# Spreading turned softmax blocks: three of sixteen DMAs on ScalarE's queue, rows in two pieces, and another order of work on VectorE and ScalarE

## The chip, the cores and the metric

The kernel runs on one NeuronCore of a Trainium2 chip. The metric is the device time of one execution in microseconds (us). The kernel before took 695.54 us, the median of three runs (694.21 to 695.82). The profiled execution took 694.21 us, and its recorded span is 692.5 us; the 1.7 us between them lie around the span.

## The reference

Eight sequences (B = 8) of 100 queries and eight contexts of 1444 rows, all of width 128, in float32. Two attentions follow one another:

```python
normed = x * rsqrt(mean(x*x) + 1e-6) * norm_w
q, k, v = heads(normed @ wq), heads(ctx @ wk), heads(ctx @ wv)   # 16 heads of 64
attn    = softmax(q @ k.T)                                       # 100 x 1444 for each head
x1      = x + (attn @ v) @ wo
out     = x1 + softmax(x1 @ ctx2.T) @ ctx2                       # ctx2 is the same context
```

The second attention has no projections: its scores are x1 times the context, and its values are the context.

## The kernel before

**Folded weights.** wq and wk are multiplied once into one 128x128 matrix a head, and so are wv and wo. The first attention then works with the raw context as its keys and as its values. 16 heads times 100 queries are 1600 rows for a batch. They are cut into 13 items: twelve of 128 rows and one of 64. The second attention is one more item, LATE, with 100 rows. It runs in the following batch's round. So a batch has 14 steps (`STEPS`), in the order of `ITEMS`, and two neighbouring steps form a group (7 groups a batch).

**A step.** TensorE computes the item's scores (L899 to L901, nine matmuls, each float32 product being split into high and low parts). VectorE takes the negated maximum of each row (L761). ScalarE computes the exponential with the sum (L593). VectorE takes the reciprocal of the sum (`invert`, L792) and writes it beside the 1444 values. GpSimd splits the last 37 columns into high and low parts (`split_tail`, L489 and L491). VectorE then turns the probabilities in 32x32 blocks into `blocks` (`turn_blocks`, L778 for the main part, L782 for the tail, which waits for GpSimd's split).

**Spreading.** A turn in 32x32 blocks does not move data between groups of 32 partitions. For each group of two items, 16 DMAs do that (`spread`, L407): source quadrant a (4) times destination quadrant k (4), 32 partitions each, from `blocks` to `turned_p`. They all stand on SP's queue. Their completion is counted for two pieces: a = 0, 1 is piece 0, and a = 2, 3 is piece 1. `blocks` has two buffers, the low region of `turned_p` three, and the high region two.

**Rounding and the second product.** ScalarE rounds a landed piece into the high region (`round_piece`, L604). GpSimd subtracts that from the low region (`take_remainder`, L500). TensorE multiplies both with the context (`products`, L997 and L999, 18 matmuls in the first half of a group and 17 in the second). Its first half waits for both remainders of the group, and for `o_normed` of the unit before. ScalarE copies half of the result out (`copy_part`, L616), and VectorE multiplies it with the other half (`take_out`, L744; L734, L749 and L752 for the late and the narrow item).

**Order.** Each engine has its own loop over `step` with a fixed order inside, and it runs its queue in that order. The lags say in which step a group's later work stands: `DMA_LAG` 3, `HI_LAG` 5, `LO_LAG` 5, `PV_LAG` 7. In a step the engines do:

- TensorE: scores(step), bank A, products(step), bank B
- VectorE: invert(step-1), maximum(step), bank A, turn_blocks(step-1), take_out, bank B
- ScalarE: round_piece, bank A, exponential(step), copy_part, bank B, and in two steps of a batch `round_ctx`
- GpSimd: split_tail(step-1), in two steps `ctx_lo` (L505), take_remainder, and in one step `stack_tail` (L465 to L474)
- SP: spread, in one step of a batch the load of the next context (L376, L378), in one the store of the output

Banks A and B are turns of one PSUM bank (`ps_m`) for side work: projected queries, the turned context, the output projection.

Of the kernel before, what the change touches and what calls it, by code (L numbers as in the profile page):

```python
# [20 lines left out]
def bass_two_cross_attentions(nc, x, ctx_in, wq, wk, wv, wo, norm_w, out):  # L21
# [21 lines left out]
    NC = len(CHUNKS)  # L43
    TURN_SLOTS = [(0, 4), (4, 4), (8, 3)]

    DMA_LAG, HI_LAG, LO_LAG, PV_LAG = 3, 5, 5, 7
    TOTAL = STEPS * B + 2 * ODD + PV_LAG + 2
    LAST_LATE = STEPS * B + ITEMS.index(LATE)

# [42 lines left out]
        return len([k for k in PIECES if k <= (group, piece)])  # L92

    def landed_value(group, piece):
        same = [k for k in GROUPS if number(k) % 2 == number(group) % 2 and k <= group and tiles(k, piece)]
        return 16 * 8 * len(same)


# [45 lines left out]
    LO_STEPS = [5, 6]  # L144
    CTX0_LO_STEPS = [1, 2]
    STACK_STEP = 4
    LOAD_STEP = 7
    STORE_STEP = 5

    def bank_uses(step, place):  # L150
# [32 lines left out]
    with ExitStack() as stack:  # L183
# [34 lines left out]
        x1_rows = sb("x1_rows", [P, D])  # L218
        late_T = sb("late_T", [P, Q])
        result = sb("result", [P, D])  # L220
        blocks = sb("blocks", [P, 2, 4, 2, SLOTS, QD])


        with ExitStack() as early:
# [129 lines left out]
            at = NC * (step % 2)  # L354
            return ps_s[0:m, at:at + NC, :].rearrange("p b n -> p (b n)")[:, 0:S]

        def move(group, a, k):

            t0, nt = tiles(group, a // 2)
            src = blocks[QD * a:QD * (a + 1), number(group) % 2, k, t0:t0 + nt, :, :]  # L360
            dst = turned_p[QD * k:QD * (k + 1), lo_region(group), 2 * a + t0:2 * a + t0 + nt, :, :]
            return dst.rearrange("p t s j -> p (t s j)").bitcast(F32), src.rearrange("p t s j -> p (t s j)")

        def of_piece(region, group, piece, n):

            t0, nt = tiles(group, piece)
            return turned_p[:, region].rearrange("p (a t) s j -> p a t (s j)", t=2)[
                :, 2 * piece:2 * piece + 2, t0:t0 + nt, 0:n]

        block = stack.enter_context(nc.Block())  # L370

        @block.sync
        def _(sp):
            def load_ctx(b):
                main = ctx_in[b:b + 1, 0:MAIN, :].rearrange("a (p j) d -> p (a j) d", j=FULL)
                sp.dma_start(ctx_raw[:, 0:FULL, :], main).then_inc(ctx_loaded, 16)  # L376
                for k in range(3):
                    sp.dma_start(ctx_raw[k * TW:k * TW + TAIL, FULL, :], ctx_in[b, MAIN:S, :])\  # L378
                        .then_inc(ctx_loaded, 16)

            sp.dma_start(x_rows[0:Q, :, :], x.rearrange("b q d -> q b d")).then_inc(x_loaded, 16)
            for i in range(2):
                half = slice(512 * i, 512 * (i + 1))
                sp.dma_start(wq_sb[:, half], wq[:, half]).then_inc(wq_loaded[i], 16)
                sp.dma_start(wk_sb[:, half], wk[:, half]).then_inc(wk_loaded[i], 16)
                if i == 0:
                    sp.dma_start(norm_col[:, :], norm_w.rearrange("(d a) -> d a", a=1)).then_inc(norm_loaded, 16)
                    sp.wait_ge(consts_begun, 1)
                    load_ctx(0)
            sp.dma_start(wv_sb[:, :], wv).then_inc(wvo_loaded, 16)  # L390
            sp.dma_start(wo_sb[:, :, :], wo.rearrange("(g e) d -> e g d", e=P)).then_inc(wvo_loaded, 16)

            def spread(group):
                b, g = group
                n = number(group)
                sp.wait_ge(block_turned, 2 * upto(STEPS * b + 2 * g + 1))
                if n >= 3:
                    sp.wait_ge(product, last_unit_no(GROUPS[n - 3]))
                elif n == 2:
                    sp.wait_ge(wvo_ready, 4)  # L400
                elif n == 0:
                    sp.wait_ge(wqk_ready, 4)
                    sp.wait_ge(xT_copied, 2)
                for a in range(4):
                    for k in range(4):
                        if tiles(group, a // 2) is not None:
                            sp.dma_start(*move(group, a, k)).then_inc(landed[a // 2][n % 2], 16)  # L407

            for step in range(TOTAL):
                b, s = divmod(step, STEPS)  # L410
                group, half = group_at(step, DMA_LAG)
                if group is not None and half == 0:
                    spread(group)
                if s == LOAD_STEP and b + 1 < B:
                    if b:
                        sp.wait_ge(bank_made, use_no(("ctx", b, NC - 1)))
                    else:
                        sp.wait_ge(ctx0_turned, NC)
                    sp.wait_ge(c_lo_done, 2 * (b + 1))
                    sp.wait_ge(stack_steps, 3 * (b + 1))  # L420
                    load_ctx(b + 1)
                if s == STORE_STEP and b >= 2:
                    sp.wait_ge(bank_read, use_no(("final", b - 2, 0)))
                    sp.dma_start(out[b - 2, :, :], result[0:Q, :]).then_inc(stored, 16)
            sp.wait_ge(bank_read, use_no(("final", B - 1, 0)))
            sp.dma_start(out[B - 1, :, :], result[0:Q, :]).then_inc(stored, 16)
            sp.wait_ge(stored, 16 * B)

        @block.gpsimd
        def _(pool):  # L430
# [63 lines left out]
            def take_remainder(group, piece):  # L494
                if group is None or tiles(group, piece) is None:
                    return
                lo = of_piece(lo_region(group), group, piece, FULL * QD)
                hi = of_piece(hi_region(group), group, piece, FULL * QD)
                pool.wait_ge(rounded, pieces_to(group, piece))
                pool.tensor_tensor(lo, lo.bitcast(F32), hi.bitcast(F32), ALU.subtract).then_inc(remainder, 1)  # L500

# [27 lines left out]
        def _(act):  # L529
# [56 lines left out]
            def exponential(step):  # L586
                item = item_at(step)
                if item is None:
# [5 lines left out]
                               bias=neg_max[0:m, s:s + 1],  # L594
                               accum_out=sums[0:m, s:s + 1]).then_inc(exped, 1)

            def round_piece(group, piece):
                if group is None or tiles(group, piece) is None:
                    return
                n = number(group)  # L600
                act.wait_ge(landed[piece][n % 2], landed_value(group, piece))
                if n >= 2:
                    act.wait_ge(product, last_unit_no(GROUPS[n - 2]))
                act.activation(of_piece(hi_region(group), group, piece, RUN),  # L604
                               of_piece(lo_region(group), group, piece, RUN).bitcast(F32), ACT.Copy)\
                    .then_inc(rounded, 1)

            def round_ctx(b, part):
# [8 lines left out]

            for step in range(TOTAL):
                b, s = divmod(step, STEPS)
                if step == 0:  # L620
                    copy_wqT(1)
                    copy_wkT(1)
                if s == OUT_STEP and b == B:
                    act.wait_ge(bank_read, use_no(("out", B - 1, 0)))
                    act.activation(x1_hi[:, :], x1_T[:, :], ACT.Copy).then_inc(x1_hi_done, 1)
                round_piece(*group_at(step, HI_LAG))
                round_bank(step, "A")
                exponential(step)
                unit = finished_at(step + 1)
                if unit is not None:  # L630
                    copy_part(unit)
                round_bank(step, "B")
                if step == 0:
                    copy_wqk(2)
                    copy_wqk(3)
                if step < 2:
                    round_ctx(0, step)
                if s in SPLIT_STEPS and 1 <= b < B:
# [15 lines left out]
        def _(dve):  # L654
# [74 lines left out]
            def take_out(unit):  # L729
# [9 lines left out]
                if what == "pair":  # L739
                    dve.wait_ge(product_part, dve_count)  # L740
                    r0 = P * ITEMS[2 * g]
                    a_by_t = [v.rearrange("p (a t j) -> p a t j", a=4, t=2)
                              for v in (ps_o[:, 0, 0:2 * P], o_part[:, :])]
                    dve.tensor_tensor(o_norm[:, r0:r0 + 2 * P].rearrange("p (t a j) -> p a t j", a=4, t=2), *a_by_t,  # L744
                                      ALU.mult).then_inc(o_normed, 1)
                else:
                    dve.wait_ge(product_part, dve_count)
# [16 lines left out]
            def turn_blocks(step):  # L764
# [4 lines left out]
                group, t = (b, s // 2), s % 2  # L769
                n = number(group)  # L770
                m = QD * quadrants(item)
                dst = blocks[0:m, n % 2, :, t, :, :].rearrange("p k s j -> p k (s j)")
                if n >= 2:
                    for piece in range(2):
                        if tiles(GROUPS[n - 2], piece) is not None:
# [19 lines left out]

            for step in range(TOTAL):
                b, s = divmod(step, STEPS)
                if step:
                    invert(step - 1)
                maximum(step)  # L800
                read_bank(step, "A")
                if step:
                    turn_blocks(step - 1)
                unit = finished_at(step + 1)
                if unit is not None:
                    take_out(unit)
                read_bank(step, "B")

        @block.tensor
        def _(pe):  # L810
# [148 lines left out]
            def products(step):  # L959
# [15 lines left out]
                    todo.append((dst, c_hi[cp][:, FULL, :], turned_p[:, hi, :, FULL, :]))  # L975
                    rinv = (ps_o[:, 0, 2 * P:4 * P], rinv_ones[:, :], turned_p[:, hi, :, FULL, :])
                else:
                    t, nq = (0, 4) if what == "late" else (1, 2)
                    w = QD * nq
                    both = ps_o[:, 0, 0:2 * w]  # L980

                    own = ps_o[:, 0, 0:w] if hi < lo else ps_o[:, 0, w:2 * w]
                    at, by = min(hi, lo), abs(hi - lo)
                    for j in range(FULL):
                        todo += [(both, c_hi[cp][:, j, :], turned_p[:, at:at + by + 1:by, t:t + 2 * nq:2, j, :]),
                                 (own, c_lo[cp][:, j, :], turned_p[:, hi, t:t + 2 * nq:2, j, :])]
                    todo.append((own, c_hi[cp][:, FULL, :], turned_p[:, hi, t:t + 2 * nq:2, FULL, :]))
                    rinv = (ps_o[:, 0, 2 * w:3 * w], rinv_ones[:, :], turned_p[:, hi, t:t + 2 * nq:2, FULL, :])
                cut = [len(todo) * k // parts for k in range(parts + 1)]
                if part == 0:  # L990
                    pe.wait_ge(remainder, pieces_to(group))
# [70 lines left out]
```

## Time and profile before

| | before |
|---|---|
| median of three runs | 695.54 us |
| profiled execution | 694.21 us |
| its span | 692.5 us |
| TensorE (PE) busy | 594.6 us, 86% |
| VectorE (DVE) busy | 454.7 us, 66% |
| ScalarE (ACT) busy | 395.3 us, 57% |
| GpSimd (POOL) busy | 467.5 us, 68% |
| DMA queue of SP, share of 16 engines | 57.1% |

Busy time does not hold the time that a queue needs to issue DMAs. SP has no busy time at all in this table, and what its queue does is seen only in the chain of waits and in a timeline of SP. A "group" in the tables of the profile is a set of like instructions; it is not the kernel's group of two steps.

### The profile page before, as it was taken

How to read it: one execution, taken by the hardware profiler on the slowest of the kernel's cores; microseconds unless marked ns; L12 is line 12 of the kernel's file. 1: busy time of each engine (PE TensorE's matmuls, PEld its weight loads, DVE VectorE, ACT ScalarE, POOL GpSimd, SP SyncE). 2: the span in 40 equal slices, each digit the busy share in tenths (PEclk: the TensorE clock that was granted, in tenths of full speed). 3: DMA queues.
4: the chain of work that ended last, by engine and by line, in shares of the span. 5: the costliest groups of instructions: out<-in, count | busy, mean ns of one | idle time of the engine just before them, and what ended most of it. 6: DMA issues, size and time to landing. Idle time of an engine off the chain costs nothing.

```text
span 692.5 us, 10637 instructions
## 1 busy us (share of the span) xinstructions
PE 594.6 (86%) x3664; PEld 536.3 (77%) x3664; DVE 454.7 (66%) x633; ACT 395.3 (57%) x505; POOL 467.5 (68%) x536
## 2 busy tenths in 40 slices
PE   5896979899899798998799899998799989985732
PEld 4785869789788698987698788988698879875622
DVE  3586488589677675788668685777758777682220
ACT  4676466567666655676566655667556655663111
POOL 3147575968598667867598668877588668976301
PEclk9999899899999898999999898999889999998875
DMA  6056646676566656675667656665667656665201
GB/s 190 1 118 145 172 114 148 152 178 145 136 150 176 145 127 149 152 174 132 140 149 184 151 126 141 153 172 130 145 142 180 153 123 149 151 155 125 56 17 31
DMA packets 49343, 94.79 MB, mean 137 GB/s; under 512 B 15210, under 2 KB 21258, under 8 KB 49290
## 3 DMA queue, kind: packets, MB, share of 16 engines
q1 hardware_dynamic: 49290, 94.12, 57.1%
q8 instruction: 29, 0.48, 0.3%
q14 instruction: 24, 0.20, 0.1%
HBM read 8.72 MB, written 0.41 MB: 13 GB/s over the span
## 4 chain that ended last, share of the span: by engine, by line
SPq 77%; issue 9%; PE 7%; DVE 4%; DMA 1%; ACT 1%; POOLq 0%; POOL 0%; DVEq 0%
SPq L407 75%; PE ps_o L999 3%; SPq L378 1%; DVE blocks L778 1%; DVE neg_max L761 1%; PE ps_m L937 1%; DMA turned_p<-blocks 1%; DMA x_rows<-in_x_dram 1%; PE ps_s L899 1%; PE ps_s L831 1%; SPq L376 1%; PE ps_s L900 1%; PE ps_s L901 1%; DVE o_norm L752 0%; PE ps_s L856 0%
## 5 line engine op out<-in xcount | busy, mean ns | idle before, releaser
L500 POOL TENSOR_TENSOR turned_p<-turned_p 128x1408 fp32r<-128x1408 f32 (+1 forms) x113 | 348.0, 3080 | 38.1 <-ACT turned_p L604 36.5
L999 PE MATMUL ps_o<-turned_p,c_hi 128*128 128x256 f32 (+2 forms) x1296 | 273.1, 305 | 28.0 <-POOL turned_p L500 19.3
L593 ACT ACTIVATE probs<-ps_s,neg_max 128x1444 f32<-128x1444 f32 (+1 forms) x112 | 164.3, 1467 | 158.6 <-DVE neg_max L761 158.5
L999 PEld LDWEIGHTS ps_o<-turned_p,c_hi 128*128 128x128 f32 x1296 | 226.4, 203 | 31.1 <-POOL turned_p L500 20.9
L778 DVE STREAM_TRANSPOSE blocks<-probs 128x1408 f32<-128x1408 f32 (+1 forms) x112 | 183.3, 1637 | 92.1 <-issue 58.3
L761 DVE TENSOR_REDUCE neg_max<-ps_s 128x1 f32<-128x1444 f32 (+1 forms) x112 | 184.8, 1650 | 63.9 <-PE ps_s L901 63.6
L604 ACT ACTIVATE turned_p<-turned_p 128x1536 fp32r<-128x1536 f32 (+1 forms) x113 | 161.3, 1428 | 81.7 <-DMA turned_p<-blocks 81.6
L999 PE MATMUL ps_o<-turned_p,c_lo 128*128 128x256 f32 (+2 forms) x704 | 199.0, 285 | 0.0
L489 POOL CAST tails<-probs 128x37 fp32r<-128x37 f32 (+1 forms) x224 | 41.2, 217 | 158.8 <-DVE probs L792 158.2
L999 PEld LDWEIGHTS ps_o<-turned_p,c_lo 128*128 128x128 f32 x704 | 145.8, 207 | 0.0
L899 PE MATMUL ps_s<-cT_hi,q_hi 128*128 128x512 f32 (+3 forms) x312 | 126.2, 405 | 2.5 <-ACT wqk L541 1.5
L900 PE MATMUL ps_s<-cT_lo,q_hi 128*128 128x512 f32 (+3 forms) x312 | 121.7, 390 | 0.0
L901 PE MATMUL ps_s<-cT_hi,q_lo 128*128 128x512 f32 (+3 forms) x312 | 121.1, 388 | 0.0
L899 PEld LDWEIGHTS ps_s<-cT_hi,q_hi 128*128 128x128 f32 (+1 forms) x312 | 60.4, 194 | 14.1 <-issue 2.4
L900 PEld LDWEIGHTS ps_s<-cT_lo,q_hi 128*128 128x128 f32 (+1 forms) x312 | 59.8, 192 | 10.7
L901 PEld LDWEIGHTS ps_s<-cT_hi,q_lo 128*128 128x128 f32 (+1 forms) x312 | 59.3, 190 | 11.3
L997 PE MATMUL ps_o<-turned_p,rinv_ones 128*128 128x256 f32 (+1 forms) x56 | 20.4, 365 | 36.6 <-POOL turned_p L500 23.6
L997 PEld LDWEIGHTS ps_o<-turned_p,rinv_ones 128*128 128x128 f32 x56 | 11.2, 199 | 43.5 <-POOL turned_p L500 40.5
L937 PE MATMUL ps_m<-o_norm,wvo 128*128 128x100 f32 x256 | 38.2, 298 | 1.6 <-DVE o_norm L744 1.5
L937 PEld LDWEIGHTS ps_m<-o_norm,wvo 128*128 128x128 f32 x256 | 35.9, 213 | 2.1 <-DVE o_norm L744 2.1
L616 ACT ACTIVATE o_part<-ps_o 128x256 f32<-128x256 f32 (+1 forms) x64 | 22.2, 346 | 25.5 <-PE ps_o L999 25.3
L491 POOL TENSOR_TENSOR tails<-probs,tails 128x37 fp32r<-128x37 f32 (+1 forms) x112 | 29.6, 264 | 9.0
(114 smaller groups left out, 414.9 us busy)
## 6 DMA issues: line engine op xcount, KB each, us to landing
turned_p<-blocks SPq DMA_DIRECT2D x824, 96.0 KB, 2.2
ctx_raw<-in_ctx_dram SPq DMA_DIRECT2D x8, 704.0 KB
turned_p<-blocks SPq DMA_DIRECT2D x80, 48.0 KB, 1.9
wq_sb<-in_L_xattn_wq_dram SPq DMA_DIRECT2D x2, 256.0 KB, 5.4
wk_sb<-in_L_xattn_wk_dram SPq DMA_DIRECT2D x2, 256.0 KB, 5.6
wv_sb<-in_L_xattn_wv_dram SPq DMA_DIRECT2D x1, 512.0 KB, 6.9
wo_sb<-in_L_xattn_wo_dram SPq DMA_DIRECT2D x1, 512.0 KB, 8.0
ctx_raw<-in_ctx_dram SPq DMA_DIRECT2D x24, 18.0 KB
```

The lines of the kernel that those rows point to most:

```text
L407: sp.dma_start(*move(group, a, k)).then_inc(landed[a // 2][n % 2], 16)
L489: pool.tensor_copy(t[0:m, c * TW:(c + 1) * TW].bitcast(F32R), src).then_inc(tail_hi, 1)
L500: pool.tensor_tensor(lo, lo.bitcast(F32), hi.bitcast(F32), ALU.subtract).then_inc(remainder, 1)
L593: act.activation(probs[step % 2][0:m, 0:S], score_tile(step, m), ACT.Exp, bias=neg_max[0:m, s:s + 1], accum_out=sums[0:m, s:s + 1]).then_i ...
L604: act.activation(of_piece(hi_region(group), group, piece, RUN), of_piece(lo_region(group), group, piece, RUN).bitcast(F32), ACT.Copy)\
L761: dve.tensor_reduce(neg_max[0:m, s:s + 1], score_tile(step, m), AX.X, ALU.max, negate=True).then_inc(maxed, 1)
L778: dve.transpose(dst[:, :, 0:FULL * QD], probs[step % 2][0:m, 0:MAIN].rearrange("p (k n) -> p k n", k=4))\
L899: pe.matmul(dst, a_hi, cT_hi[cp][:, c0:c0 + w], start=True, stop=False)
L900: pe.matmul(dst, a_hi, cT_lo[cp][:, c0:c0 + w], start=False, stop=False)
L901: t = pe.matmul(dst, a_lo, cT_hi[cp][:, c0:c0 + w], start=False, stop=True)
L937: t = pe.matmul(ps_m[:, 0, 0:Q], wvo[:, head_cols(h)], o_norm[:, Q * h:Q * (h + 1)], start=(h == 0), stop=(h == H - 1))
L999: t = pe.matmul(*todo[i], start=(i == 0), stop=(i == len(todo) - 1))
```

## The change

Sixteen DMAs a group stay, with the same bytes, but three of them (source quadrant 3, destination quadrants 1 to 3) are issued by ScalarE in the new function `spread_rest`. The tile `blocks` has its dimensions k and t swapped, and `turned_p` orders its eight quadrant tiles by t and then a, where it was a and then t. With that, a DMA of two items moves two runs of 1536 bytes for each partition, where it moved one of 3072, and `take_out` writes without a rearrangement. `HI_LAG` becomes 4, and `round_piece` goes to the end of ScalarE's step. `copy_part` and `take_out` go to the beginning of the next step. `invert` goes behind `maximum`. The load of the next context goes from SP's step 7 to step 9.

```diff
-    DMA_LAG, HI_LAG, LO_LAG, PV_LAG = 3, 5, 5, 7
+    DMA_LAG, HI_LAG, LO_LAG, PV_LAG = 3, 4, 5, 7
-    LOAD_STEP = 7
+    LOAD_STEP = 9
-        blocks = sb("blocks", [P, 2, 4, 2, SLOTS, QD])
+        blocks = sb("blocks", [P, 2, 2, 4, SLOTS, QD])
+        ACT_MOVES = [(3, 1), (3, 2), (3, 3)]
+        def move(group, piece, a, k):
+            n = number(group)
             t0, nt = tiles(group, piece)
+            src = blocks[QD * a:QD * (a + 1), n % 2, t0:t0 + nt, k, :, :]
+            dst = turned_p[QD * k:QD * (k + 1), lo_region(group), :, :, :]\
+                .rearrange("p (t a) s j -> p t a (s j)", t=2)[:, t0:t0 + nt, a, :]
+            return dst.bitcast(F32), src.rearrange("p t s j -> p t (s j)")
...
+                for piece, a, k in MOVES:
+                    if tiles(group, piece) is not None and (a, k) not in ACT_MOVES:
+                        sp.dma_start(*move(group, piece, a, k)).then_inc(landed[piece][n % 2], 16)
...
+            def spread_rest(group, half):
+                if group is None or half == 1 or tiles(group, 1) is None:
+                    return
+                b, g = group
+                n = number(group)
+                act.wait_ge(block_turned, 2 * upto(STEPS * b + 2 * g + 1))
+                if n >= 3:
+                    act.wait_ge(product, last_unit_no(GROUPS[n - 3]))
+                elif n == 2:
+                    act.wait_ge(wvo_ready, 4)
+                for a, k in ACT_MOVES:
+                    act.dma_start(*move(group, 1, a, k)).then_inc(landed[1][n % 2], 16)
...
 # scalar, in a step
+                unit = finished_at(step)
+                if unit is not None:
+                    copy_part(unit)
...
-                round_piece(*group_at(step, HI_LAG))
                 round_bank(step, "A")
                 exponential(step)
-                unit = finished_at(step + 1)
-                if unit is not None:
-                    copy_part(unit)
                 round_bank(step, "B")
...
+                spread_rest(*group_at(step, DMA_LAG))
+                round_piece(*group_at(step, HI_LAG))
...
 # vector, in a step
-                if step:
-                    invert(step - 1)
+                unit = finished_at(step)
+                if unit is not None:
+                    take_out(unit)
                 maximum(step)
                 read_bank(step, "A")
                 if step:
+                    invert(step - 1)
                     turn_blocks(step - 1)
-                unit = finished_at(step + 1)
-                if unit is not None:
-                    take_out(unit)
                 read_bank(step, "B")
```

## Rows read from the trace of the kernel before

**Rows 1.** The page, the chain that ended last, shares of the span by line.

```profile
SPq L407 75%; PE ps_o L999 3%; SPq L378 1%; DVE blocks L778 1%; DVE neg_max L761 1%; PE ps_m L937 1%; DMA turned_p<-blocks 1%; DMA x_rows<-in_x_dram 1%; PE ps_s L899 1%; PE ps_s L831 1%; SPq L376 1%; PE ps_s L900 1%; PE ps_s L901 1%; DVE o_norm L752 0%; PE ps_s L856 0%
```

**Rows 2.** Timeline of SP's queue, merged: start us, us, what, count.

```profile
218.68 0.53 SPq L376 DMA_DIRECT2D ctx_raw<-in_ctx_dram  x1
...
220.56 63.84 SPq L407 DMA_DIRECT2D turned_p<-blocks  x96
284.44 0.51 SPq L424 DMA_DIRECT2D out_dram<-result  x1
285.06 10.05 SPq L407 DMA_DIRECT2D turned_p<-blocks  x16
295.21 0.52 SPq L376 DMA_DIRECT2D ctx_raw<-in_ctx_dram  x1
```

**Rows 3.** The line L407 by itself: duration ns min/median/max, first and last start.

```profile
L407 SPq DMA_DIRECT2D turned_p<-blocks x904: 507/592/2131, 37.7 to 679.8; - x181
```

**Rows 4.** The same for two DMAs of many short runs, L391 and L381.

```profile
L391 SPq DMA_DIRECT2D wo_sb<-in_L_xattn_wo_dram x1: 741/741/741, 5.8 to 5.8; - x1
...
L381 SPq DMA_DIRECT2D x_rows<-in_x_dram x1: 403/403/403, 0.8 to 0.8; - x1
```

**Rows 5.** The waits: us in total, times, longest us.

```profile
POOL tails L489 <- DVE probs L792: 158.2, 84, 17.1
ACT turned_p L604 <- DMA turned_p<-blocks: 81.6, 48, 8.3
...
PEld ps_o L997 <- POOL turned_p L500: 40.5, 22, 6.6
```

**Rows 6.** Timeline of all engines: start us, us, what [idle before, releaser].

```profile
303.79 0.37 ACT L616 ACTIVATE o_part<-ps_o 128x256 f32<-128x256 f32 x1
...
304.45 0.39 DVE L744 TENSOR_TENSOR o_norm<-ps_o,o_part 128x256 f32<-128x256 f32 x1
...
305.81 0.60 PE L856 MATMUL ps_m<-ident,ctx_raw 128*128 128x128 f32 x4
...
306.17 0.37 PE L997 MATMUL ps_o<-turned_p,rinv_ones 128*128 128x256 f32 x1
...
307.59 0.67 DVE L683 TENSOR_TENSOR cT_lo<-ps_m,cT_hi 128x512 fp32r<-128x512 f32 x1
...
308.43 0.40 PE L899 MATMUL ps_s<-cT_hi,q_hi 128*128 128x512 f32 x1
...
310.21 0.35 PE L901 MATMUL ps_s<-cT_hi,q_lo 128*128 128x420 f32 x1
...
311.62 0.12 DVE L792 RECIPROCAL probs<-sums 64x1 f32<-64x1 f32 x1
311.66 1.63 DVE L761 TENSOR_REDUCE neg_max<-ps_s 128x1 f32<-128x1444 f32 x1
...
312.46 3.23 POOL L500 TENSOR_TENSOR turned_p<-turned_p 128x1408 fp32r<-128x1408 f32 x1
...
316.05 0.19 PEld L997 LDWEIGHTS ps_o<-turned_p,rinv_ones 128*128 128x128 f32 x1 [0.65 <-POOL turned_p L500]
```

**Rows 7.** Windows, of L761 alone: us, DVE busy (count), PEclk, DMA share, GB/s.

```profile
83.00:617.00 534.00, 161.63 (x98) 0.95 0.63 149
```

**Rows 8.** Timeline of POOL in a batch's steps 4 to 6.

```profile
424.03 0.29 POOL L465 CAST tail_a<-ctx_raw 128x128 fp32r<-128x128 f32 x1
...
426.23 0.46 POOL L474 TENSOR_TENSOR c_hi<-tail_a,c_hi 128x128 fp32r<-128x128 f32 x1
...
427.31 1.82 POOL L505 TENSOR_TENSOR c_lo<-ctx_raw,c_hi 128x768 fp32r<-128x768 f32 x1
...
433.55 1.58 POOL L505 TENSOR_TENSOR c_lo<-ctx_raw,c_hi 128x640 fp32r<-128x640 f32 x1
```

**Rows 9.** Lines of ACT, shapes kept apart: count | busy us, mean ns | idle before.

```profile
L604 ACT ACTIVATE turned_p<-turned_p 128x1536 fp32r<-128x1536 f32 x103 | 152.9, 1484 | 59.8 <-DMA turned_p<-blocks 59.6
L593 ACT ACTIVATE probs<-ps_s,neg_max 128x1444 f32<-128x1444 f32 x96 | 140.9, 1467 | 142.7 <-DVE neg_max L761 142.6
```

More of the change, by code:

```diff
@@ L94, in landed_value @@
     def landed_value(group, piece):
-        same = [k for k in GROUPS if number(k) % 2 == number(group) % 2 and k <= group and tiles(k, piece)]
+        same = [k for k in PIECES if k[1] == piece and number(k[0]) % 2 == number(group) % 2 and k[0] <= group]
         return 16 * 8 * len(same)
@@ L355, in score_tile @@
             return ps_s[0:m, at:at + NC, :].rearrange("p b n -> p (b n)")[:, 0:S]
[L357 to L364, printed above, removed]
+        MOVES = [(a // 2, a, k) for a in range(4) for k in range(4)]
+        ACT_MOVES = [(3, 1), (3, 2), (3, 3)]
+        def move(group, piece, a, k):
+            n = number(group)
             t0, nt = tiles(group, piece)
-            return turned_p[:, region].rearrange("p (a t) s j -> p a t (s j)", t=2)[
-                :, 2 * piece:2 * piece + 2, t0:t0 + nt, 0:n]
+            src = blocks[QD * a:QD * (a + 1), n % 2, t0:t0 + nt, k, :, :]
+            dst = turned_p[QD * k:QD * (k + 1), lo_region(group), :, :, :]\
+                .rearrange("p (t a) s j -> p t a (s j)", t=2)[:, t0:t0 + nt, a, :]
+            return dst.bitcast(F32), src.rearrange("p t s j -> p t (s j)")
         block = stack.enter_context(nc.Block())
@@ L403, in spread @@
                     sp.wait_ge(xT_copied, 2)
[L404 to L407, printed above, removed]
+                for piece, a, k in MOVES:
+                    if tiles(group, piece) is not None and (a, k) not in ACT_MOVES:
+                        sp.dma_start(*move(group, piece, a, k)).then_inc(landed[piece][n % 2], 16)
             for step in range(TOTAL):
@@ L496, in take_remainder, with part @@
                     return
-                lo = of_piece(lo_region(group), group, piece, FULL * QD)
-                hi = of_piece(hi_region(group), group, piece, FULL * QD)
+                t0, nt = tiles(group, piece)
+                def part(region):
+                    return turned_p[:, region].rearrange("p (t a) s j -> p t a (s j)", t=2)[
+                        :, t0:t0 + nt, 2 * piece:2 * piece + 2, 0:FULL * QD]
+                lo, hi = part(lo_region(group)), part(hi_region(group))
                 pool.wait_ge(rounded, pieces_to(group, piece))
@@ L600, in round_piece, with part @@
                 n = number(group)
+                t0, nt = tiles(group, piece)
+                def part(region):
+                    return turned_p[:, region].rearrange("p (t a) s j -> p t (a s j)", t=2)[
+                        :, t0:t0 + nt, 2 * RUN * piece:2 * RUN * (piece + 1)]
                 act.wait_ge(landed[piece][n % 2], landed_value(group, piece))
@@ L603, in round_piece @@
                     act.wait_ge(product, last_unit_no(GROUPS[n - 2]))
-                act.activation(of_piece(hi_region(group), group, piece, RUN),
-                               of_piece(lo_region(group), group, piece, RUN).bitcast(F32), ACT.Copy)\
+                act.activation(part(hi_region(group)), part(lo_region(group)).bitcast(F32), ACT.Copy)\
                     .then_inc(rounded, 1)
@@ L741, in take_out @@
                     r0 = P * ITEMS[2 * g]
[L742 to L744 removed]
+                    dve.tensor_tensor(o_norm[:, r0:r0 + 2 * P], ps_o[:, 0, 0:2 * P], o_part[:, :],
                                       ALU.mult).then_inc(o_normed, 1)
@@ L771, in turn_blocks @@
                 m = QD * quadrants(item)
-                dst = blocks[0:m, n % 2, :, t, :, :].rearrange("p k s j -> p k (s j)")
+                dst = blocks[0:m, n % 2, t, :, :, :].rearrange("p k s j -> p k (s j)")
                 if n >= 2:
@@ L977, in products @@
                 else:
-                    t, nq = (0, 4) if what == "late" else (1, 2)
+                    t0, nq = (0, 4) if what == "late" else (4, 2)
                     w = QD * nq
@@ L984, in products @@
                     for j in range(FULL):
[L985 to L988, printed above, removed]
+                        todo += [(both, c_hi[cp][:, j, :], turned_p[:, at:at + by + 1:by, t0:t0 + nq, j, :]),
+                                 (own, c_lo[cp][:, j, :], turned_p[:, hi, t0:t0 + nq, j, :])]
+                    todo.append((own, c_hi[cp][:, FULL, :], turned_p[:, hi, t0:t0 + nq, FULL, :]))
+                    rinv = (ps_o[:, 0, 2 * w:3 * w], rinv_ones[:, :], turned_p[:, hi, t0:t0 + nq, FULL, :])
                 cut = [len(todo) * k // parts for k in range(parts + 1)]
```

## The prediction

> **What bounds the kernel now.** I read the chain of waits first. SP's issuing of the spreading DMAs holds 75% of it [rows 1]. The timeline of SP says why: its queue issues without a pause, and the context load returns after 295.21 - 218.68 = 76.5 us, one batch [rows 2]. Inside that time stand 96 + 16 issues of L407 in 63.84 + 10.05 us, so 0.66 us each. An issue takes 0.592 us in the median, and some take up to 2.13 us [rows 3]. The rest is the load, the store and the steps between them, 2.6 us. SP is therefore full, and 76.5 us a batch (5.45 us a step: 534 us for 98 maxima [rows 7]) is its rate. Then I read the waits: ScalarE waits 81.6 us for landed blocks, which are behind SP. But there is a second story. GpSimd waits 158.2 us in 84 places for VectorE's reciprocal, and TensorE 40.5 us in 22 places for GpSimd's remainder [rows 5]. The timeline shows these two as one chain: reciprocal at 311.62, remainder from 312.46 to 315.69, TensorE's product at 316.05 [rows 6].
>
> **SP's relief.** SP issues 13 where it had 16. A batch costs it 91 x 0.66 + 2.6 = 63 us. By itself that would allow 13.5 us less a batch. That holds if an issue keeps its price though a DMA now has two runs for each of 32 partitions. The nearest rows are DMAs of many runs: L381 moves 800 runs of 512 bytes and took 0.403 us, L391 1024 runs and took 0.741 us [rows 4]. I take 0.60, nearest to SP's present 0.592, and keep 0.40 and 0.74 as ends. Even at 0.74 SP needs about 91 x 0.81 + 2.6 = 76 us.
>
> **The moved reciprocal.** This is where I expect the gain to be lost. Now `invert(step-1)` stands ahead of `maximum(step)`. At 311.62 the reciprocal went first, and the maximum of 1.63 us after it [rows 6]. After the change the maximum goes first. GpSimd cannot split the tail, nor start the second piece's remainder queued behind the split, until it is done. In step 2g+6 this remainder releases the group's product in step 2g+7. TensorE issues that product ahead of scores(2g+8), and the maximum of step 2g+8 needs these scores. So a closed loop over two steps arises, which the old order did not have:
> maximum 1.63; reciprocal to the start of the remainder 312.46 - 311.62 = 0.84 (the split is in it); remainder 3.23; hand-over to TensorE, my estimate from the hand-overs between engines in the same rows, 0.1; the first half of the product 308.43 - 306.17 = 2.26; the scores 310.56 - 308.43 = 2.13 [rows 6]. The sum is 10.2 us for two steps, 71.3 us for a batch of seven.
> To that come, in a batch:
> - VectorE's bank A reads, which stand between maximum and reciprocal in 4 or 5 of the 7 even steps: a read takes up to 0.67 [rows 6]. I take 0.5 x 4.5 = 2.2 us (ends 0 and 3.0).
> - The burst of GpSimd in steps 4 to 6. The tail stacking takes 426.69 - 424.03 = 2.7 us, and two `ctx_lo` 1.82 and 1.58 [rows 8]. Counted from the maximum of step 4: its remainder ends at 5.7, the stacking at 8.4, then split 0.66, ctx_lo 1.82, remainder 3.23 (14.1), split 0.66, ctx_lo 1.58, remainder 3.23 give 19.5. A free loop would be there at 10.2 + 5.7 = 15.9. I take 3.6 us (ends 1.5 and 3.6).
> - The group with the late item: its second remainder has half the columns (-1.6), and its product 23 matmuls where 18 took 2.26 (+0.6): -1.0 us.
> - TensorE's clock. Its granted mean was 0.95 in the steady stretch [rows 7], so a tenth of the time was at 1.2 GHz, not 2.4. SP hid that. In the new loop 4.39 us are TensorE's and would double, 14.6 for 10.2; a tenth of 78 us at 30% loss is 2.3 us (ends 1 and 3).
> - The context load two steps later. The rows show issue at 295.21 and first use at 305.81, 10.6 us [rows 2, 6]. After the change the load follows 13 issues behind the turn of step 8, at about 12 us after that step's maximum, and TensorE wants it at 15.5 to 16. At the core's 149 GB/s [rows 7] 704 KB take 4.7 us. I take 0.5 us (ends 0 and 1.3).
>
> The sum is 71.3 + 2.2 + 3.6 - 1.0 + 2.3 + 0.5 = 78.9 us a batch against 76.5: +2.4, for seven steady batches +17 us.
>
> **ScalarE.** Its issues stand behind the exponential of 1.47 us [rows 9]; while this runs, its queue may issue, so of 3 x 0.64 = 1.9 us some 0.4 stay exposed. The order after gives ScalarE and VectorE their own loop: exponential 1.47, rounding 1.48, copy 0.37, `take_out` 0.39, maximum 1.63, exponential 1.47, issues, rounding 1.48 [rows 6, 9]. That is 8.3 us, about 9.5 with the exposed 0.4 and the bank copies. It is under 10.2, so the maximum's wait for `take_out` and the three issues cost nothing while the GpSimd loop covers them; without that cover this loop would be the bound. The bounds of an issue on ScalarE are those of rows 4; that none of it is hidden is the upper end.
>
> **Other edits.** HI_LAG with its new place puts the rounding between the same two exponentials as before: 0. The swapped dimensions leave sizes and counts of every instruction: 0; were the two runs slower on the DMA engines, the cover is that landing is no longer late (SP has 15 us to spare a batch). The head: the first four groups, up to the first products, save at most 12 x 0.64 = 7.7 us of issue; I take -5 (ends -7.7 and 0). The tail: the last group's chain has three issues less on SP, -2 (ends -2 and 0).
>
> **Sum.** 692.5 + 17 - 5 - 2 = 702.5 us of span, with 1.7 around it 704.2. The profiled execution was 1.3 us under the median of the runs, so I say 705.
>
> A rule of the Trainium skill weighs on the side of slower. "Perfetto Trace Analysis", section "DMA Instruction — HWDGE (DVE, Sync)", states that the generator of descriptors is locked for exclusive use while a queue issues, and that it is shared. No row here shows two queues at once. By that rule SP and ScalarE would hold each other up, which is the second rival below; "DMA: Bandwidth & Descriptors", section "Issuing engines are not separate DMA queues", says on the contrary that a second issuing engine saves the sequencer's time, which is the sum above.
>
> **Rivals.**
> 1. The loop holds, but its additions hide in each other: burst 1.5, clock 1, load 0. Then 71.3 + 2.2 + 1.5 - 1.0 + 1 = 75.0 a batch, -1.5 x 7 - 7 = -17: 678 us. For it: steps with idle TensorE come together with the burst. Against it: GpSimd's parts of the burst are in one queue and can't overlap.
> 2. The issues collide. While SP spreads a group (8.3 us) ScalarE issues its three. If they take turns, an issue on ScalarE lasts some 1.3 us, three 3.8, of which 1.5 hide. ScalarE's loop is 8.3 + 2.3 + bank copies 0.9 = 11.5 us, and with the rest 82 us a batch: +5.5 x 7 - 7 = +31, 727 us. It decides from an issue of about 0.95 us on ScalarE. For it: each step's SP issuing covers that moment. Against: no row shows the price.
> 3. Two runs double the issue, 1.18 us: SP would need 91 x 1.25 + 2.6 = 116 us a batch, far over 800 us in all; half of that step, 0.9 us, gives 91 x 0.97 + 2.6 = 91, +14.5 x 7 = 790 us. It decides from 0.8 us an issue. Against it stand both rows 4.
> 4. The change does what it seems to, and SP's relief counts in full: then TensorE is next, with 2 x 4.39 x 7 = 61.5 us a batch, 65 at a clock of 0.95, and some 3 of side work: 68, -8.5 x 7 - 7 = -67, 630 us. Against it: the loop of 10.2 us is made of waits in the code and durations of rows.
>
> **How the numbers follow.** Forecast 0.46 (own range 694 to 716), rival 1 0.20, rival 2 0.18, rival 3 0.07, rival 4 0.09. The predicted time is the forecast's, 705. The range is 674 to 736: it takes in rivals 1 and 2 and leaves out 3 and 4. A change within 0.3% (about 2 us) can't be told from none. Faster: rivals 1 and 4 and a little of the forecast's low end, 0.32. Same: 0.10. Slower: 0.58.
>
> **What would show it.** Right: in the profile after, SP's queue pauses in each group; the waits of TensorE (L997) for GpSimd's L500 grow well over 40.5 us and come in nearly every group; maxima two steps apart stand 10.2 to 11 us apart, and the time from step 4 to step 6 is longer; landed blocks are hardly waited for. Rival 2: DMA issues on ScalarE far over 0.64 us, and a late rounding ahead of a late maximum. Rival 3: SP's median issue over 0.8. Wrong altogether: steady steps under 5.1 us, which the loop forbids, or TensorE waiting for something other than GpSimd.

## The result and the profile after

The kernel after takes 727.94 us (median of four runs, 723.35 to 735.34) against 695.68 us before: a ratio of 1.0446, 95% interval 1.0372 to 1.0522. It is slower by 4.5%. One of the four executions, 735.34 us, belongs to the slower of two states of the chip, so the ratio and the differences below leave it out and take the kernel after at 726.4 us, the mean of the other three. The profiled execution took 722.83 us with a span of 721.1 us. The forecast was 705 us, in the range 674 to 736. The direction and the range were right, and the loop that was named is there. The size was not: 31 us were lost where 9 were forecast, and the measured time lies above the forecast's own range of 694 to 716 us. The experiments below show which terms of the sum are to blame.

The page of the kernel after, the shares of its chain by line:

```profile
POOL turned_p L504 17%; PE ps_o L1019 14%; SPq L406 10%; DVE neg_max L782 6%; DMA ctx_raw<-in_ctx_dram 4%; PE ps_s L919 4%; PE ps_s L921 3%; PE ps_s L920 3%; POOL c_lo L509 3%; DVE blocks L799 2%; POOL tails L488 2%; PE ps_o L1017 2%; POOL tails L490 1%; ACT probs L597 1%; ACT turned_p L627 1%
```

SP's issuing falls from 75% [rows 1] to 10%. In its place stands a mixture: GpSimd's remainder (L504), TensorE's product (L1019) and scores (L919 to L921), VectorE's maximum (L782). These are the members of the loop. A fifth entry was not expected at that size: the load of the context, 4%.

The waits of the kernel after: engine and line, for whom, us in total, times, longest.

```profile
POOL tails L488 <- DVE probs L813: 216.5, 88, 21.8
...
DVE o_norm L765 <- ACT o_part L638: 72.9, 48, 9.3
PEld ps_o L1017 <- POOL turned_p L504: 63.8, 39, 4.9
...
PE ps_m L876 <- DMA ctx_raw<-in_ctx_dram: 25.0, 7, 6.1
```

ScalarE's wait for landed blocks goes from 81.6 us to 12.8. GpSimd's wait for the reciprocal grows from 158.2 to 216.5, TensorE's for the remainder from 40.5 us in 22 places to 63.8 in 39 [rows 5]. Two waits were small before: VectorE's for ScalarE's copy (20.3 us, now 72.9), and TensorE's for the context (0.5 us, now 25.0), once in each of the seven batches that load one.

One turn of the loop in the kernel after, from its timeline: start us, us, what [idle before, releaser].

```profile
385.48 1.66 DVE L782 TENSOR_REDUCE neg_max<-ps_s 128x1 f32<-128x1444 f32 x1 [4.82 <-PE ps_s L921]
...
387.25 0.15 DVE L813 RECIPROCAL probs<-sums 128x1 f32<-128x1 f32 x1
...
388.14 3.20 POOL L504 TENSOR_TENSOR turned_p<-turned_p 128x1408 fp32r<-128x1408 f32 x1
...
391.40 0.39 PE L1017 MATMUL ps_o<-turned_p,rinv_ones 128*128 128x256 f32 x1 [1.84 <-POOL turned_p L504]
...
392.51 1.47 ACT L597 ACTIVATE probs<-ps_s,neg_max 128x1444 f32<-128x1444 f32 x1 [2.13 <-DVE neg_max L782]
392.57 1.34 ACTq L612 DMA_DIRECT2D turned_p<-blocks  x2
...
393.66 0.39 PE L919 MATMUL ps_s<-cT_hi,x_hi 128*100 128x512 f32 x1
...
395.81 1.66 DVE L782 TENSOR_REDUCE neg_max<-ps_s 100x1 f32<-100x1444 f32 x1 [1.53 <-PE ps_s L921]
```

From maximum to maximum two steps later are 10.33 us, against 10.2 by the sum. Maximum and a small bank read 1.77, reciprocal to remainder 0.89, remainder 3.20, hand-over 0.06, product 2.26, scores 2.15. Before, the reciprocal was ahead of the maximum, and the split could start at once [rows 6]. The two lines of ScalarE show something else: its queue issues DMAs at 392.57 while the exponential that began at 392.51 is still running.

### The profile page after: what moved, and what is told of

Same layout as the page of the kernel before. It is cut to its first block, busy times and chain, and to the rows that moved or that the text cites. A ratio compares the mean times of both kernels' runs of the same rounds, so it can differ in the third digit from the quotient of the medians.

```text
span 721.1 us, 10691 instructions
## 1 busy us (share of the span) xinstructions
PE 591.0 (82%) x3664; PEld 528.3 (73%) x3664; DVE 453.3 (63%) x633; ACT 398.4 (55%) x505; POOL 464.6 (64%) x536
## 4 chain that ended last, share of the span: by engine, by line
PE 29%; POOL 26%; DVE 12%; SPq 12%; issue 10%; DMA 5%; ACT 4%; ACTq 1%; POOLq 0%; DVEq 0%
POOL turned_p L504 17%; PE ps_o L1019 14%; SPq L406 10%; DVE neg_max L782 6%; DMA ctx_raw<-in_ctx_dram 4%; PE ps_s L919 4%; PE ps_s L921 3%; PE ps_s L920 3%; POOL c_lo L509 3%; DVE blocks L799 2%; POOL tails L488 2%; PE ps_o L1017 2%; POOL tails L490 1%; ACT probs L597 1%; ACT turned_p L627 1%
## 5 line engine op out<-in xcount | busy, mean ns | idle before, releaser
L504 POOL TENSOR_TENSOR turned_p<-turned_p 128x1408 fp32r<-128x1408 f32 (+1 forms) x113 | 347.4, 3076 | 13.0 <-ACT turned_p L627 13.0
L1019 PE MATMUL ps_o<-turned_p,c_hi 128*128 128x256 f32 (+2 forms) x1296 | 271.1, 304 | 26.8 <-POOL turned_p L504 17.8
L782 DVE TENSOR_REDUCE neg_max<-ps_s 128x1 f32<-128x1444 f32 (+1 forms) x112 | 185.4, 1655 | 103.6 <-PE ps_s L921 103.5
L1019 PEld LDWEIGHTS ps_o<-turned_p,c_hi 128*128 128x128 f32 x1296 | 225.1, 202 | 29.9 <-POOL turned_p L504 18.2
L1019 PE MATMUL ps_o<-turned_p,c_lo 128*128 128x256 f32 (+2 forms) x704 | 197.7, 283 | 0.0
L488 POOL CAST tails<-probs 128x37 fp32r<-128x37 f32 (+1 forms) x224 | 40.9, 215 | 216.5 <-DVE probs L813 216.5
L1019 PEld LDWEIGHTS ps_o<-turned_p,c_lo 128*128 128x128 f32 x704 | 144.6, 205 | 0.0
L919 PE MATMUL ps_s<-cT_hi,q_hi 128*128 128x512 f32 (+3 forms) x312 | 123.9, 397 | 2.0 <-ACT wqk L545 1.5
L920 PE MATMUL ps_s<-cT_lo,q_hi 128*128 128x512 f32 (+3 forms) x312 | 119.8, 384 | 0.0
L921 PE MATMUL ps_s<-cT_hi,q_lo 128*128 128x512 f32 (+3 forms) x312 | 119.6, 383 | 0.0
L919 PEld LDWEIGHTS ps_s<-cT_hi,q_hi 128*128 128x128 f32 (+1 forms) x312 | 58.8, 188 | 13.1 <-issue 1.6
L765 DVE TENSOR_TENSOR o_norm<-ps_o,o_part 128x256 f32<-128x256 f32 x48 | 20.4, 425 | 72.9 <-ACT o_part L638 72.9
L921 PEld LDWEIGHTS ps_s<-cT_hi,q_lo 128*128 128x128 f32 (+1 forms) x312 | 58.1, 186 | 11.0
L920 PEld LDWEIGHTS ps_s<-cT_lo,q_hi 128*128 128x128 f32 (+1 forms) x312 | 58.3, 187 | 10.4
L1017 PEld LDWEIGHTS ps_o<-turned_p,rinv_ones 128*128 128x128 f32 x56 | 11.5, 205 | 64.0 <-POOL turned_p L504 63.8
L957 PE MATMUL ps_m<-o_norm,wvo 128*128 128x100 f32 x256 | 36.0, 286 | 4.0 <-DVE o_norm L765 3.9
L957 PEld LDWEIGHTS ps_m<-o_norm,wvo 128*128 128x128 f32 x256 | 32.7, 199 | 6.6 <-DVE o_norm L765 6.6
```

The lines of the kernel that those rows point to most:

```text
L488: pool.tensor_copy(t[0:m, c * TW:(c + 1) * TW].bitcast(F32R), src).then_inc(tail_hi, 1)
L782: dve.tensor_reduce(neg_max[0:m, s:s + 1], score_tile(step, m), AX.X, ALU.max, negate=True).then_inc(maxed, 1)
L919: pe.matmul(dst, a_hi, cT_hi[cp][:, c0:c0 + w], start=True, stop=False)
L920: pe.matmul(dst, a_hi, cT_lo[cp][:, c0:c0 + w], start=False, stop=False)
L921: t = pe.matmul(dst, a_lo, cT_hi[cp][:, c0:c0 + w], start=False, stop=True)
L957: t = pe.matmul(ps_m[:, 0, 0:Q], wvo[:, head_cols(h)], o_norm[:, Q * h:Q * (h + 1)], start=(h == 0), stop=(h == H - 1))
```

## Experiments

Eleven kernels ran, in three sets, each set with runs of the kernel before on its own chip (medians 695.4, 695.3 and 696.9 us). The kernel after itself was not run again beside them, and its three executions spread over 8 us, so a difference to it is good to a few us. L numbers are those of each kernel.

### Load back in step 7 (kernel after)

```diff
-    LOAD_STEP = 9
+    LOAD_STEP = 7
```

> The kernel after, with the context load back in SP's step 7. Theory (the loop through GpSimd, plus a late load): TensorE's waits for the load, 25.0 us in seven places in the profile after, go, and most of them are time: 703 to 710 us. Rival (the waits for the load lie beside the GpSimd loop, as the prediction's 0.5 us a batch has it): 724 to 728 us.

Measured: 696.67 us, ratio to before 1.0022 (0.9999 to 1.0045). The late load costs 30 us of the 31 that the change loses, once the rest is in place. That is more than the theory's 703 to 710 us allowed. The rival, which was the prediction's own 0.5 us a batch, is out.

### Reciprocal back ahead of the maximum (kernel after)

```diff
                 unit = finished_at(step)
                 if unit is not None:
                     take_out(unit)
+                if step:
+                    invert(step - 1)
                 maximum(step)
                 read_bank(step, "A")
                 if step:
-                    invert(step - 1)
                     turn_blocks(step - 1)
```

> The kernel after, with the reciprocal back ahead of the maximum, everything else as after (load in step 9 too). Theory (the late reciprocal closes the loop that costs): the loop opens, 1.6 us less for two steps where nothing else is late; the load's waits stay, and the loop of ScalarE and VectorE through copy_part and take_out is next at about 9.5 us: 695 to 710 us, TensorE's waits for L504 well under half. Rival (copy_part and take_out at the step's start are what holds the kernel): within 5 us of 728 us.

Measured: 700.09 us, ratio 1.0076 (1.0048 to 1.0104), 26 us less than the kernel after. The theory holds: TensorE's wait for the remainder shrinks from 63.8 to 4.6 us. The wait for the load stays, 29.3 us in seven places.

### Three moves on ScalarE, nothing else (kernel before)

```diff
# sync
-                        if tiles(group, a // 2) is not None:
+                        if tiles(group, a // 2) is not None and (a, k) not in ACT_MOVES:
# scalar, with spread_rest as in the change
                 round_bank(step, "B")
...
+                spread_rest(*group_at(step, DMA_LAG))
```

> The kernel before, with the same three moves of sixteen issued by ScalarE behind its bank B work; one run of 3072 bytes, all orders and steps as before. Theory (SP's issue time bounds the kernel before, and only the order of work took the gain away): SP has 63 us of work a batch, TensorE about 68 us: 640 to 670 us. Rival (two queues hold each other up, or the issues on ScalarE cost as much as SP gains): 685 to 705 us, with issues on ScalarE near 1.3 us.

Measured: 632.62 us, ratio 0.9106 (0.9073 to 0.9139). This one edit makes the kernel 9% faster, which is more than the theory's 640 to 670 us, and the rival's price is far off. It was in the change all along. The page of this kernel, the chain's shares:

```profile
PE 49%; POOL 23%; DVE 8%; SPq 7%; issue 6%; ACT 4%; DMA 1%; ACTq 1%; POOLq 0%
```

TensorE is busy for 90% of the span and has half of the chain. SP has 7%.

### Reciprocal behind the maximum, nothing else (kernel before)

```diff
-                if step:
-                    invert(step - 1)
                 maximum(step)
                 read_bank(step, "A")
                 if step:
+                    invert(step - 1)
                     turn_blocks(step - 1)
```

> The kernel before, with only the reciprocal moved behind the maximum and bank A. Theory (the loop through GpSimd is over SP's 76.5 us a batch by itself, 78.4 without the late load): 705 to 712 us. Rival (SP's rate covers the later reciprocal): 694 to 698 us.

Measured: 698.12 us, ratio 1.0047 (1.0029 to 1.0066). This missed the theory's 705 to 712 and is nearest to the rival. The loop was there, though. One of the waits of this kernel:

```profile
PEld ps_o L996 <- POOL turned_p L500: 85.3, 47, 5.1
```

TensorE waits for the remainder in 47 places, not 22, and SP's share of the chain falls from 77% to 32%. Two limits of almost the same rate lie upon each other, so one hides the other. Which rate the loop has by itself had to be measured without SP's limit, and that is the experiment "late reciprocal without SP's limit" below.

### Load and reciprocal both back (kernel after)

The two diffs above together.

> The kernel after with both undone: load in step 7 and reciprocal ahead of the maximum. What stays of the change is three moves on ScalarE, two runs a partition, and copy_part, take_out and round_piece in their new places. Theory (copy_part and take_out in their new places make the loop exponential, rounding, copy, take_out, maximum, exponential, issues, rounding of 9.5 us for two steps, which is over TensorE's own work): 650 to 672 us, VectorE's waits for the copy (L638) still 70 us or more. Rival (load and reciprocal were all that was lost): 630 to 640 us, as the kernel before with three moves on ScalarE.

Measured: 670.23 us, ratio 0.9639 (0.9585 to 0.9694). The theory's range holds. The two effects add up: 30 + 26 = 56, and 726 - 670 = 56. What remains above 632 us is shown by one wait:

```profile
DVE o_norm L765 <- ACT o_part L638: 80.5, 48, 8.4
```

### Late load alone (kernel before)

```diff
-    LOAD_STEP = 7
+    LOAD_STEP = 9
```

> The kernel before with only the context load moved to SP's step 9. Theory (the load is late wherever it stands behind a full queue: SP is behind here, so two groups' issues of 10.2 us each go ahead of it, one more than the 10.6 us between issue and use allow): 705 to 730 us, with TensorE waiting for the context. Rival (the late load costs only where the loop through GpSimd also runs): 694 to 698 us.

Measured: 723.4 us, ratio 1.0412 (1.036 to 1.0464). TensorE waits 63.4 us in seven places for the context. By itself this one number costs 28 us in the kernel before. So the late load needs no loop to do harm.

### Two runs a partition, with and without moves on ScalarE

The tiles `blocks` and `turned_p`, `move`, `of_piece` and the operands of the products as in the change, nothing else.

> The kernel before with three moves on ScalarE, and with the tiles of the kernel after (two runs of 1536 bytes for each partition). Theory (the second run costs 6 ns an issue): 630 to 637 us, as with one run. Rival (two runs make transfers land later, and ScalarE's rounding waits for them): 640 to 660 us.

> The kernel before with only the tiles of the kernel after: two runs a partition, all on SP. Theory (6 ns more for each of 904 issues on a full queue): 698 to 703 us. Rival (nothing): 694 to 697 us; (an issue by descriptors, which the other queue hid): 715 us and more.

Measured: 632.45 us with three moves on ScalarE (0.9103; 0.9058 to 0.9148), the same as with one run. On the kernel before it is 704.32 us (1.0143; 1.0099 to 1.0188), a little more than the theory's 698 to 703 us. The median issue goes from 592 [rows 3] to 598 ns, which for 904 issues on the full queue is 5.4 us; 9 were measured. The other 3 to 4 us are not accounted for. Here a small price per issue counted where SP's queue was full, and not where it had slack.

### copy_part and take_out back too (kernel after)

```diff
# scalar
-                unit = finished_at(step)
-                if unit is not None:
-                    copy_part(unit)
...
                 exponential(step)
+                unit = finished_at(step + 1)
+                if unit is not None:
+                    copy_part(unit)
# vector: take_out(finished_at(step + 1)) behind turn_blocks(step - 1), as before
```

> The kernel after with load, reciprocal, copy_part and take_out all in their old places; of the order of work only round_piece's new place at the end of ScalarE's step is left. Theory (the 38 us between 670 and 632 us are the place of copy_part and take_out): 628 to 638 us, VectorE's wait for the copy back near 19 us. Rival (it is round_piece behind the issues on ScalarE): 660 us or more.

Measured: 634.65 us (0.91; 0.9076 to 0.9125). VectorE's wait for the copy is 18.2 us, not 80.5. The place of copy_part and take_out costs 36 us where nothing else is late. The new place of round_piece is worth 2 us at most (634.65 against 632.45).

### Late reciprocal without SP's limit (kernel before with three moves on ScalarE)

The diff of "reciprocal behind the maximum", on the kernel of 632.6 us.

> The kernel before with three moves on ScalarE (632.6 us) and with the reciprocal behind the maximum. Here neither SP nor the load nor copy_part covers the loop maximum, reciprocal, split, remainder, product, scores. Theory (that loop by itself runs at 77 to 78 us a batch, as fast as SP's full queue): 688 to 700 us. Rival (the late reciprocal costs some 28 us wherever SP isn't full, as between 700 and 728 us): 655 to 665 us.

Measured: 683.52 us, ratio 0.9804 (0.977 to 0.9837). Both ranges miss. The value is 4.5 us under the theory's and 18.5 above the rival's: the late reciprocal costs 51 us here, not 28. The rows are the maximum of step 12 in the first batch and in the last, from the timeline.

```profile
79.40 1.66 DVE L777 TENSOR_REDUCE neg_max<-ps_s 128x1 f32<-128x1444 f32 x1 [2.40 <-PE ps_s L916]
...
614.75 1.66 DVE L777 TENSOR_REDUCE neg_max<-ps_s 128x1 f32<-128x1444 f32 x1 [2.62 <-PE ps_s L916]
```

Between the two rows lie seven batches in 535.4 us, 76.5 us each. In the kernel before the same two maxima start at 82.88 and 617.22 us, 76.3 us a batch. The granted clock from 83 to 560 us is 0.98. That settles the miss of 698 us: SP's full queue and the loop run at the same rate. It also says where the 12 us are by which this kernel is quicker than the kernel before: not in the steady batches (1 us more), but ahead of the first row (3.5 us) and behind the last (9.8 us).

### The two ctx_lo on VectorE (kernel before with three moves on ScalarE)

```diff
# gpsimd: ctx_lo(b, ...) for 1 <= b left out; vector, behind take_out:
+                if s in LO_STEPS and 1 <= b < B:
+                    part = LO_STEPS.index(s)
+                    j0, j1 = SPLIT_SLOTS[part]
+                    dve.wait_ge(c_hi_done, 2 * b + part + 1)
+                    dve.tensor_tensor(c_lo[b % 2][:, j0:j1, :], ctx_raw[:, j0:j1, :],
+                                      c_hi[b % 2][:, j0:j1, :].bitcast(F32), ALU.subtract).then_inc(c_lo_done, 1)
```

> The kernel before with three moves on ScalarE, and with the two ctx_lo of each later batch on VectorE, not on GpSimd. Theory (GpSimd's burst in steps 4 to 7 is what is left above TensorE's own rate: steps 4 to 8 take 23.8 us where two of the others take 18.4): 608 to 622 us. Rival (TensorE sets those steps too): 628 to 635 us.

Measured: 618.25 us (0.887; 0.8843 to 0.8897), the fastest of all, 11% under the kernel before. In the window from 83 to 540 us its TensorE is busy 447 of 457 us at a granted clock of 1.00:

```profile
83.00:540.00 457.00, 447.47 (x2971) 407.55 (x2970) 404.27 (x529) 320.92 (x401) 368.81 (x425) 1.00 0.68 168
```

GpSimd's burst [rows 8] was the last thing between the engines and TensorE's own rate.

## Why the prediction was right, and where it was not

**What was right, and what was luck.** SP's relief and the loop through the late reciprocal are both real, and the loop stands where the prediction drew it. But "slower" was to follow from that loop alone: 78.4 us a batch without the load, against 76.5 before. By itself the loop takes 76.5 us. It takes back 51 of the 63 us that SP gains, and the new places of the copy take the rest. With the load back in step 7 the kernel after is as fast as the kernel before (696.67 us, ratio 1.0022). The slowdown of 4.5% is the late load, on which the sum put 0.5 us a batch. That the direction came out right, and that the wide range holds the time, is in part luck. The second rival's price was 727 us, almost the measured time, and its mechanism is not there. The prediction's own sign of being "wrong altogether", TensorE waiting for something other than GpSimd, came in part: 25.0 us for the context.

**SP's relief: right.** Removing three issues of sixteen from SP gives 63 us (695.4 to 632.6). The fourth rival's price, 630 us, is what the edit gives alone. An issue with two runs has a median of 598 ns, where 0.60 was taken; the third rival is out.

**The loop: right in place, 1.9 us a batch too high in size.** Its nominal turn was put at 10.2 us, and 10.33 were seen. Two of the additions can be checked where the loop runs alone (the kernel of 683.5 us). The starts of its maxima, averaged over six batches, stand 10.4 to 10.7 us apart for two steps in the ordinary places, 9.3 across the late item's group, and 11.7 and 13.1 in the burst. The burst adds 11.7 + 13.1 - 2 x 10.6 = 3.6 us, as forecast; the late group takes 1.3 off, where 1.0 was. The ordinary places average 10.5 us, 0.3 above the nominal turn, so bank reads and clock together add some 2.4 us a batch where 2.2 + 2.3 were taken. The granted clock in this loop was 0.98, where the sum took the 0.95 of the kernel before [rows 7]. Why the clock fell less often in this loop than before was not tested.

**The context load: the step that failed.** The term put 0.5 us on it; it costs 30 us in all, some 4 us for each of the seven loads. Here is one of the seven in the kernel after, from its timelines, and windows of all engines around it (busy us and count of PE, PEld, DVE, ACT and POOL, then clock, DMA share, GB/s):

```profile
397.57 0.59 SPq L376 DMA_DIRECT2D ctx_raw<-in_ctx_dram  x1
...
398.27 3.20 POOL L504 TENSOR_TENSOR turned_p<-turned_p 128x1408 fp32r<-128x1408 f32 x1
...
401.08 1.64 DVE L782 TENSOR_REDUCE neg_max<-ps_s 64x1 f32<-64x1444 f32 x1
...
402.68 0.63 PE L876 MATMUL ps_m<-ident,ctx_raw 128*128 128x128 f32 x4 [2.96 <-DMA ctx_raw<-in_ctx_dram]
403.07 0.37 PE L1017 MATMUL ps_o<-turned_p,rinv_ones 128*128 128x256 f32 x1
...
404.58 0.15 DVE L813 RECIPROCAL probs<-sums 100x1 f32<-100x1 f32 x1
...
406.81 0.40 PE L919 MATMUL ps_s<-cT_hi,q_hi 128*128 128x512 f32 x1
```

```profile
399.00:402.60 3.60, 0.72 (x4) 0.26 (x2) 2.14 (x4) 1.71 (x3) 2.47 (x1) 1.00 0.84 274
402.60:406.80 4.20, 4.12 (x22) 4.15 (x23) 2.68 (x6) 2.85 (x4) 1.92 (x4) 0.59 0.75 181
```

The lateness itself was sized too small. TensorE waited 25.0 us for the seven loads, 3.6 us each, where 0.5 was said. The issue was forecast at 12 us after step 8's maximum, the transfer at 4.7 us, and TensorE's need at 15.5 to 16 us. Over the seven loads the issue came at 12.1 to 13.1 us, its first use 5.0 to 6.4 us later, and TensorE was free for it at 14.2 to 15.8 us (in the first batch at 12.1). The 4.7 us were worked out with the mean rate of all the core's DMAs [rows 7], which is not a rate of this load.

The lateness is then passed on in three ways. First, the product behind the load's work on TensorE starts at 403.07, 1.6 us after its remainder ended (398.27 + 3.20). Second, TensorE had stood idle for 3.0 us, and its granted clock, 1.00 up to 402.60, was 0.59 in the next window, so most of that window was at 1.2 GHz: the half product took 406.81 - 403.07 = 3.74 us, where it takes 2.26 at the full clock, another 1.5 us. Third, on VectorE the reciprocal stands behind bank A's read now, and bank A waits for the load: it came at 404.58, 1.9 us after the maximum had ended. That the third link is not what decides is seen in the kernel with the early reciprocal: the load costs 30 us there too (700 against 670).

**ScalarE: wrong where it said nothing.** The loop through copy_part and take_out was put at 9.5 us for two steps and called covered by the 10.2. In the kernel of 670 us, where it decides, its maxima are 9.9 to 10.2 us apart in the ordinary places; the sum was some 0.5 us low. But "covered" was wrong. With the late reciprocal in both, the kernel with the old places takes 683.5 us and that with the new ones 696.7 (two-run tiles and round_piece's place included, worth 2 us by the pair of 632.5 and 634.7). So 11 to 13 us come from a loop that was forecast to be hidden. The traces show where most of it is: from the maximum of step 2 to that of step 4 the kernel of 683.5 us takes 9.3 us and the kernel after 10.8 (means of six batches); between the kernels of 634.7 and 670 us it is 9.2 and 10.8. With the new places the late item's group saves nothing, which is 1.5 us a batch, some 10 us in all. Which wait makes it so was not followed. Of the three issues (median 624 ns) the exponential hides two; about 0.6 us is exposed in the turn shown above, where 0.4 was said.

**Head and tail.** The head was forecast to save 5 us and lost 2: the maximum of step 12 of the first batch starts at 84.9 us, before at 82.9. The first late load falls in it, with the longest wait, 6.1 us. The tail saved 2.3 us from the last batch's step 12 to the end, where 2 was said.

**The account of the whole.** By kernels: 695.4 before; -63 for SP's relief; +51 for the late reciprocal; +13 for the places of the copy, the rounding and the tiles; +30 for the late load; 726. Each term is the difference of two measured kernels in this order, so the sum closes by itself and is no test of them; in another order they are other numbers (the copy's place costs 36 us with the early reciprocal). The forecast had the first two in one term of the loop. It was then short by the load, 30 for 3.5, and the copy, 13 for 0, and too high by 1.9 us a batch in the loop. By the trace of the kernel after: its seven steady batches, from 84.9 to 648.1 us, take 80.5 us each where 78.9 were forecast, which is 12 us of the 19 by which its span passes the forecast of 702.5; the other 7 are the head.

**Two queues that issue: the second rival fell.** An issue of ScalarE has a median of 624 ns and one of SP 598 in the kernel after, where SP alone had 592 with one run [rows 3] and 598 with two:

```profile
L612 ACTq DMA_DIRECT2D turned_p<-blocks x168: 553/624/1970, 38.6 to 701.8; - x168
```

```profile
L406 SPq DMA_DIRECT2D turned_p<-blocks x736: 517/598/1976, 37.0 to 708.1; - x184
```

That is far under the 0.95 us from which the rival would decide. The Trainium skill, "Perfetto Trace Analysis", section "DMA Instruction — HWDGE (DVE, Sync)", has the descriptor generator locked by one queue at a time; if it is, the lock costs at most some 30 ns an issue here by the medians. The Trainium skill, "DMA: Bandwidth & Descriptors", section "Issuing engines are not separate DMA queues", says that more issuing engines save the sequencer's time, and the 63 us of the kernel with three moves agree with it. The same section of the Trainium skill calls that time usually small beside the DMA. Here an issue took 0.59 us where a transfer landed 2.2 us after its issue, but the transfers overlap and the issues of one queue don't [rows 2], and so the issues were the bound.

## What to carry to other kernels

When one limit is relieved, each wait that the same change moves must be costed at the new rate, not the old: the limit before had hidden all of them. Draw the loops through in-order queues (what stands behind this instruction, and does that come back to it) and put a number on each; a loop near the old limit is almost invisible in a test on the old kernel (698 us) and costs 51 us on the relieved one. A transfer that arrives late costs more than its lateness where TensorE stands idle for it. And take a change apart: one edit of this one was worth 9%, and the others cost more than it gave.

## What the runs showed that was not expected

TensorE's granted clock differed from kernel to kernel: a mean of 0.95 in the steady stretch of the kernel before, 0.98 with the loop alone, 1.00 over 457 us in which TensorE was busy for 447. ScalarE's queue issues DMAs while its engine computes, so two of three 0.6 us issues vanish behind an exponential of 1.47 us. And two losses of 26 and 30 us added up, while a third of 36 us shrank to 13 beside one of them.
